# A retention block's opening with seven load buffers and W loaded last, and its convolution with four taps in one product on four groups of 32 columns

## The edit

The ring for x_n has seven buffers (both `sret` buffers join it), W's four loads follow the last tile of x_n into buffers that the ring has let go, and the matrices of the global network move into other tiles. `scale_w` is done behind the statistics, two of the four scalings behind cycle 1 of tile 0, and tile 0's attention moves into the first round of the main loop. The convolution changes its form: 16 DMAs a tile copy `xnb` within the core into `xq`, where partition group q of 32 holds 32 channels shifted by q steps, so that one contraction over 128 partitions sums four taps of 32 channels. A chunk then has four products of 32 output columns each, on the four column groups, one product of one column for the right edge of the tile, and one for the fifth tap with a diagonal matrix. The halo's right side is written by VectorE instead of GpSimd. The order of some of ScalarE's and TensorE's work in the opening follows, as does the place of three activations in the main loop; these lines are left out here.

```diff
--- before.py
+++ after.py
...
@@ -133,9 +136,12 @@
         w2b = sb("w2b", [P, NCH, 512], BF16)
         w3b = sb("w3b", [P, 4, 256], BF16)
         w4b = sb("w4b", [P, 2, P], BF16)
-        gw2b = sb("gw2b", [P, 4, 256], BF16)
-        gw3b = sb("gw3b", [P, 2, P], BF16)
-        diag = sb("diag", [P, 40, P], BF16)
+
+        diag = sb("diag", [P, 16, P], BF16)
+        taps = sb("taps", [P, 32, 32], BF16)
+        fold = sb("fold", [P, 32], F32)
+
+        xq = sb("xq", [P, 4, NCH, TT], BF16)
...
@@ -180,9 +183,18 @@
         xr = [sb(f"xr{i}", [P, NCH * TT], F32) for i in range(2)]
         pb = [e_(nc.psum_tensor(f"pb{i}", [P, 512], F32)) for i in range(8)]
-        gw1b = sv_[1][:].bitcast(BF16).rearrange("p (c m) -> p c m", c=NCH)
+
+        gw1b = pre[:].rearrange("p a b t -> p (a b t)").bitcast(BF16).rearrange("p (c m) -> p c m", c=NCH)
         vs_flat = Vs[:].rearrange("p c t -> p (c t)")
-        ring = [xr[0], xr[1], Zb, vs_flat, xn[2]]
+        ring = [xr[0], xr[1], Zb, vs_flat, xn[2], sv_[0], sv_[1]]
+
+        w_stage = [(Zb, 9), (vs_flat, 10), (sv_[0], 12), (sv_[1], 13)]
+
+        gw2b = xsum
+        gw3b = h3[0][:, :, 0:P]
+        bnst = kt[0][:, 0:48].rearrange("p (a b c) -> p a b c", a=4, b=2)
+        sd = kt[1][:, 0:NB]
+        rm = kt[1][:, NB:2 * NB]
...
@@ -292,17 +308,17 @@
             sync.dma_start(out=srb[:], in_=sr_h.broadcast_to([P, 4])).then_inc(s_small, 16)
             def ring_load(i):
-                if i >= 5:
-                    sync.wait_ge(s_z, i - 4)
-                sync.dma_start(out=ring[i % 5][:, :], in_=xr_h[i]).then_inc(s_rl[i % 5], 16)
+                if i >= 7:
+                    sync.wait_ge(s_z, i - 6)
+                sync.dma_start(out=ring[i % 7][:, :], in_=xr_h[i]).then_inc(s_rl[i % 7], 16)
             def x_load(k):
                 sync.dma_start(out=xn[k % 3][:], in_=xt[k]).then_inc(s_x[k % 3], 16)
             def w_load(i):
-                if i >= 2:
-                    sync.wait_ge(s_wc, i - 1)
-                sync.dma_start(out=sv_[i % 2][:], in_=wts_h[i]).then_inc(s_wst[i % 2], 16)
+                buf, tile = w_stage[i]
+                sync.wait_ge(s_z, tile + 1)
+                sync.dma_start(out=buf[:, :], in_=wts_h[i]).then_inc(s_wst[i], 16)
             def mr_load(k):
                 if k >= 3:
...
+            def quads(k):
+
+                if k >= 1:
+                    key = ("a", k - 1, 3)
+                    sync.wait_ge(s_full[slot[key][0]], slot[key][1] + 1)
+                    sync.wait_ge(s_halo, k)
+                else:
+                    sync.wait_ge(s_lead, 1)
+                sync.wait_ge(s_cast, k + 1)
+                for q in range(4):
+                    w = TT if q < 3 else TT - 1
+                    for r in range(4):
+                        sync.dma_start(out=xq[32 * q:32 * q + 32, r, :, 0:w],
+                                       in_=xnb[k % 2][32 * r:32 * r + 32, :, q:q + w]).then_inc(s_xq, 16)
+
             ring_load(0)
             x_load(0)
             ring_load(1)
             ring_load(2)
             x_load(1)
-            ring_load(3)
-            ring_load(4)
-            w_load(0)
-            w_load(1)
-            for i in range(5, 10):
+            for i in range(3, NT):
                 ring_load(i)
-            w_load(2)
-            ring_load(10)
-            ring_load(11)
-            w_load(3)
-            for i in range(12, NT):
-                ring_load(i)
+            for i in range(4):
+                w_load(i)
+            quads(0)
             for h in range(2):
                 sync.wait_ge(s_mrT, h + 1)
                 dst = scr[h * 4096:(h + 1) * 4096].rearrange("(j i q) -> i j q", i=4, q=32)
@@ -347,6 +371,8 @@
                     else:
                         sync.wait_ge(s_out3, k)
                     mean_spread(k + 2)
+                if k + 1 < NT:
+                    quads(k + 1)
                 if k + 3 < NT:
                     mr_load(k + 3)
                 if k == NT - 1:
@@ -372,26 +398,30 @@
             pool.affine_select(out=ident, in_=ident, pattern=[[1, P]], compare_op=ALU.is_equal, fill=0.0,
                                base=0, channel_multiplier=-1).then_inc(s_id, 1)
             pool.wait_ge(s_small, 32)
-            for i in range(40):
-                d = pool.affine_select(
+            for i in range(16):
+                c = SV_CW + 5 * (i // 2) + 3 + i % 2
+                pool.affine_select(
                     out=diag[:, i, :],
-                    in_=svec[:, SV_CW + i:SV_CW + i + 1].broadcast_to([P, P]),
+                    in_=svec[:, c:c + 1].broadcast_to([P, P]),
                     pattern=[[1, P]], compare_op=ALU.is_equal, fill=0.0,
                     base=0, channel_multiplier=-1)
-            d.then_inc(s_diag, 1)
+            pool.wait_ge(s_id, 2)
+            pool.tensor_add(out=fold[:], in0=ident[:, 0:32], in1=ident[:, 32:64]).then_inc(s_fold, 1)
+            for q in (2, 3):
+                pool.wait_ge(s_fold, q - 1)
+                pool.tensor_add(out=fold[:], in0=fold[:], in1=ident[:, 32 * q:32 * q + 32]).then_inc(s_fold, 1)
+            pool.wait_ge(s_fold, 3)
+            pool.tensor_mul(out=taps[:], in0=fold[:].unsqueeze(1).broadcast_to([P, 32, 32]),
+                            in1=svec[:, SV_C4:SV_C4 + 32].unsqueeze(2).broadcast_to([P, 32, 32])).then_inc(s_diag, 1)
...
             def halo(k):
-                if k + 1 < NT:
-                    pool.wait_ge(s_xn, k + 2)
-                    pool.tensor_copy(out=xnb[k % 2][:, :, TT + 2:TT + 4], in_=ct(xn[(k + 1) % 3])[:, :, 0:2])
-                    if k >= 1:
-                        pool.wait_ge(s_ev, 4 * k)
-                    pool.tensor_copy(out=xnb[(k + 1) % 2][:, :, 0:2],
-                                     in_=ct(xn[k % 3])[:, :, TT - 2:TT]).then_inc(s_halo, 1)
-                else:
-                    pool.wait_ge(s_ev, 4 * (k - 1))
-                    pool.memset(xnb[k % 2][:, :, TT + 2:TT + 4], 0.0).then_inc(s_halo, 1)
+                pool.wait_ge(s_xn, k + 1)
+                if k >= 1:
+                    pool.wait_ge(s_ev, 4 * k)
+                pool.tensor_copy(out=xnb[(k + 1) % 2][:, :, 0:2],
+                                 in_=ct(xn[k % 3])[:, :, TT - 2:TT]).then_inc(s_halo, 1)
             def add_x(k):
...
@@ -680,6 +710,17 @@
                     dve.tensor_mul(out=ct(xn[k % 3]), in0=ct(xn[k % 3]),
                                    in1=MR[:, TT:2 * TT].unsqueeze(1).broadcast_to([P, NCH, TT])).then_inc(s_xn, 1)
+            def right_edge(k):
+
+                if k >= 2:
+                    dve.wait_ge(s_ev, 4 * (k - 1))
+                if k + 1 < NT:
+                    dve.wait_ge(s_xn, k + 2)
+                    dve.tensor_copy(out=xnb[k % 2][:, :, TT + 2:TT + 4],
+                                    in_=ct(xn[(k + 1) % 3])[:, :, 0:2]).then_inc(s_right, 1)
+                else:
+                    dve.memset(xnb[k % 2][:, :, TT + 2:TT + 4], 0.0).then_inc(s_right, 1)
+
             def pair_sum(k):
...
@@ -858,29 +899,20 @@
             dve.tensor_sub(out=w1b[:, 2:4, :], in0=w1b[:, 2:4, :], in1=w1b[:, 6:8, :]).then_inc(s_wx, 1)
             pair_sum(0)
             stats(2)
+            normalise(1)
+            right_edge(0)
             inverse(2)
-            normalise(1)
             scan(0)
             stats(3)
-            inverse(3)
-            scale_w(0)
-            scale_w(1)
-            stats(4)
-            inverse(4)
-            turn(0)
-            stats(5)
-            inverse(5)
-            scale_w(2)
-            stats(6)
-            inverse(6)
-            scale_w(3)
-            for g in range(7, 10):
+            for g in range(4, 10):
                 stats(g)
-                inverse(g)
-            turn(1)
+                inverse(g - 1)
+                if g == 5:
+                    turn(0)
+            inverse(9)
             dve.wait_ge(s_r, len(GROUPS))
             settle(dve.tensor_mul(out=by_tile(rm), in0=stat[:, :, 0, :], in1=stat[:, :, 1, :]))
-            dve.reduce_sum(out=rmsum[:], in_=rm[:], axis=AX.X)
+            dve.reduce_sum(out=rmsum[:], in_=rm, axis=AX.X)
             dve.wait_ge(s_sv, 1)
             dve.wait_ge(s_car, 1)
             dve.wait_ge(s_z, NT)
...
@@ -888,6 +920,9 @@
             dve.wait_ge(s_full[4], slot["gz"][1] + 1)
             dve.tensor_scalar(out=gcvb[:], in0=pb[4][:, 0:8], scalar1=pb[4][:, 8:9], scalar2=float(1.0 / T),
                               op0=ALU.add, op1=ALU.mult).then_inc(s_gd, 1)
+            turn(1)
+            scale_w(0)
+            scale_w(1)
             dve.wait_ge(s_ga, 3)
             settle(dve.tensor_mul(out=tgf[:, 1:2], in0=tgf[:, 0:1], in1=srb[:, 2:3]))
             dve.tensor_scalar(out=c0col[:], in0=tgf[:, 1:2], scalar1=0.7, scalar2=0.1, op0=ALU.mult, op1=ALU.add)
@@ -895,6 +930,9 @@
             for k in range(NT):
                 cycle1(k)
+                if k == 0:
+                    scale_w(2)
```

(170 more changed lines are left out.)

8 lines of the change are left out of this document (removed).

## What the kernel has to compute

```python
xn = layernorm(x)
s_t = a * s_{t-1} + (1 - a) * xn_t               # a scan over the steps, per channel
s = S @ W.T + b + conv5(xn) + conv_b             # conv5: depthwise, five taps, padding 2
gf = sigmoid(gelu(gelu(mean_t(xn) @ g1) @ g2) @ g3)
out = xn
for _ in range(3):
    tf = sigmoid(gelu(gelu(gelu(out @ w1) @ w2) @ w3) @ w4)
    coupling = 0.1 + 2 * adaptive_range * (0.7 * gf + 0.3 * tf - 0.5)
    out = out + coupling * twist(out)            # twist: a signed permutation of channel quarters
y = x + s * silu(out)
```

## The kernel as it stood

| what | value |
|---|---|
| time, median of 3 runs | 746.95 us (746.76 to 747.53) |
| the profiled execution | 747.2 us; span of its slowest core 745.6 us (all cores 741.3 to 745.6) |
| TensorE busy | 629.3 us, 84% of the span, 5544 matmuls |
| weight loads, beside the matmuls | 522.8 us, 70% |
| VectorE busy | 599.2 us, 80% |
| ScalarE busy | 541.3 us, 73% |
| GpSimd busy | 69.8 us, 9% |
| convolution's matmuls (L1022) | 640, 92.7 us |
| W's matmuls (L1017) | 1024, 135.7 us |
| DMA | 95.48 MB, mean 128 GB/s |

### Its profile

How to read it: one execution, slowest core, us unless ns; L and a number is a source line. 1 busy time by engine, 2 the same in 40 slices (tenths; PEclk the granted TensorE clock), 3 DMA queues, 4 the chain that set the end, 5 groups by cost and what they waited for, 6 DMA issues and landing times.

```text
span 745.6 us, 16025 instructions; the slowest of 8 cores (741.3 to 745.6 us)
## 1 busy us (share of the span) xinstructions
PE 629.3 (84%) x5544; PEld 522.8 (70%) x5544; DVE 599.2 (80%) x884; ACT 541.3 (73%) x1084; POOL 69.8 (9%) x112
## 2 busy tenths in 40 slices
PE   2327565799999999999999999999999999999860
PEld 0215343578888888888888888888888888888740
DVE  1598582379898989898989898888888888887847
ACT  0016512388989898989898989797979797979561
POOL 6000000000202020202020202020202020200000
PEclk9559886799999999999999999999999999999985
DMA  8996992301555555554546454545454545440532
GB/s 143 311 271 201 289 245 81 87 16 46 84 159 82 160 85 157 82 159 86 150 86 155 88 154 88 148 94 148 95 146 96 146 94 142 91 114 9 163 58 113
DMA packets 28238, 95.48 MB, mean 128 GB/s; under 512 B 2304, under 2 KB 16640, under 8 KB 19200
## 3 DMA queue, kind: packets, MB, share of 16 engines
q0 software_dynamic: 4896, 35.13, 27.2%
q1 hardware_dynamic: 23264, 59.33, 24.7%
HBM read 67.68 MB, written 16.81 MB: 113 GB/s over the span
## 4 chain that ended last, share of the span: by engine, by line
DVE 36%; issue 26%; ACT 18%; PE 13%; DMA 5%; DVEq 1%; ACTq 0%; SPq 0%
PE pb L984 9%; ACT h L470 6%; ACT h L448 5%; DMA xr<-x_n 5%; DVE xn L801 5%; DVE bnst L628 3%; DVE pre L734 3%; DVE pre L775 3%; DVE tk L722 3%; ACT h L477 2%; ACT Us L463 2%; DVE Vs L762 2%; PE pb L998 2%; DVE pre L741 2%; DVE Zb L805 1%
## 5 line engine op out<-in xcount | busy, mean ns | idle before, releaser
L984 PE MATMUL pb<-h,w2b 128*128 128x256 bf16 x1536 | 189.1, 276 | 24.0 <-ACT h L470 14.9
L984 PEld LDWEIGHTS pb<-h,w2b 128*128 128x128 bf16 x1536 | 147.0, 99 | 59.6 <-issue 40.1
L1017 PE MATMUL pb<-svb,wtsb 128*128 128x256 bf16 x1024 | 135.7, 277 | 0.0
L1017 PEld LDWEIGHTS pb<-svb,wtsb 128*128 128x128 bf16 x1024 | 100.7, 99 | 14.5 <-issue 1.6
L470 ACT ACTIVATE h<-pre,svec_s 128x256 bf16<-128x256 f32 x256 | 109.6, 513 | 1.3 <-DVE pre L741 0.6
L477 ACT ACTIVATE h<-pb,svec_s 128x256 bf16<-128x256 f32 x192 | 82.3, 495 | 22.0 <-PE pb L984 21.2
L1022 PE MATMUL pb<-xnb,diag 128*128 128x256 bf16 x640 | 92.7, 276 | 0.0
L697 DVE TENSOR_TENSOR_SCAN scanb<-a_s,carry,xn 128x256 f32<-128x256 f32 x128 | 83.9, 728 | 0.1
L722 DVE TENSOR_SCALAR tk<-tk,c1col,c0col 128x256 f32<-128x256 f32 x48 | 19.7, 410 | 71.1 <-ACT tk L488 70.9
L1022 PEld LDWEIGHTS pb<-xnb,diag 128*128 128x128 bf16 x640 | 63.1, 99 | 8.5
L497 ACT ACTIVATE sret<-pb,bsum 128x256 f32<-128x256 f32 x128 | 51.2, 463 | 15.1 <-PE pb L1022 15.1
(11 more groups left out here) (122 smaller groups left out, 889.8 us busy)
## 6 DMA issues: line engine op xcount, KB each, us to landing
xr<-x_t POOLq DMA_DIRECT2D x15, 1024.0 KB, 9.6
y_t<-xr SPq DMA_DIRECT2D x15, 1024.0 KB, 4.1
xn<-MR SPq DMA_DIRECT2D x14, 1024.0 KB, 5.0
xn<-x_t POOLq DMA_DIRECT2D x14, 1024.0 KB, 8.9
xr<-x_n SPq DMA_DIRECT2D x7, 1024.0 KB, 21.4
sret<-w_ret_t SPq DMA_DIRECT2D x4, 1024.0 KB, 29.3
MR<-scr_stats SPq DMA_DIRECT2D x14, 256.0 KB, 7.2
xn<-x_t SPq DMA_DIRECT2D x3, 1024.0 KB, 23.4
```

Of the source, the lines that this page charges most:

```text
L984: i = pe.matmul(out=bank[:, m * TT:(m + 1) * TT], lhsT=w2b[:, cc, e * P:(e + 1) * P], rhs=h1[c == 0][:, cc, :], start=(cc == 0), stop=(cc ...
L1017: pe.matmul(out=o, lhsT=wtsb[:, c, e * P:(e + 1) * P], rhs=svb[:, c, :], start=(c == 0), stop=False)
```

## On the chip

The kernel now needs 0.57% more time.

| | before | after |
|---|---|---|
| time, median of 20 runs | 747.27 us | 752.46 us |
| ratio to before (95% interval) | | 1.0057 (1.0039 to 1.0075) |
| span of the slowest core in the profile | 745.6 us | 749.1 us |
| gate open, cycle 1 of tile 0 begins | 130.1 us | 116.8 us |
| cycle 1 of tile 0 to that of tile 1 | 37.7 us | 43.8 us |

A forecast was written before the change was run, and what follows sets the result against it. The prediction took arrivals to bound the opening and TensorE the main loop, the vector engine close behind. From 746.95 us it took 14 us for the opening and 13 us for the convolution: about 720 us, range 697 to 746.

The forecast's parts named there:

- the convolution's saving: Main loop: four taps cost one product plus loads; 0.2 us saved a chunk, at most 25 us, 13 us counted.
- The opening, forecast at 14 us net: Before cycle 1 of tile 0: gate opens some 20 us earlier, about 6 us given back, net 14 us.
- 6 us were to be given back in tile 0: Tile 0: its attention moves into the first cycle and two scalings of W follow cycle 1, about 6 us.
- seven buffers close that gap: Opening, 60 to 80 us: seven buffers for x_n close the gap of a DMA share of only 0.64.
- the statistics then end near 97 us: Opening: with W behind x_n, statistics end near 97 us; x_n's last tile had reached the vector engine at 117.13 us.
- TensorE is the bound: 280 to 680 us: TensorE, busy 389 of 400 us, sets the time; the vector engine is close behind at 355 us.
- a loop through VectorE's work at some 34.5 us: Main loop: rotation, spread, addition, normalisation, finish and the next cycle form a loop of some 34.5 us.
- The products of the opening's sums over the steps: Eight z products on four column groups, 0.86 us apart, taken as evidence that such products run together.
- The copies, forecast to eat half of a saving: Each tile: copying 2 MB in 512-byte rows while the next x is added loses half the saving; 13 us remain.
- strongest way to the slower side: Small rows delay added x by 4 us, 14 tiles lose 2 us each, opening gains only 14: 761 us; slower 0.11.

## Afterwards

### Why the prediction was wrong

The main cause: the copies that feed the four-tap products are late. There is one buffer `xq`, and they start only when the tile's last attention product is done; sixteen issues in one queue take some 15 to 16 us, the last copy lands 4 to 6.5 us later, and TensorE waits for it, 11.8 us in all in the profile. That cost 12 us: the whole change took 1.0057 of the time before, and without the copies from tile 1 on it took 0.9896, with tiles of 37.4 instead of 38.2 us. It is more than the opening's gain of 1%, which the same opening with the old convolution showed alone (738.06 us). A second buffer was not tried.

By the ratios the kernel ended some 31 us above the forecast of 720 us: 12 us are this wait, 13 us the convolution's saving, which was forecast and did not come at all, and 6 us the opening's shortfall.

- **The opening, forecast at 14 us net.** The mechanism was right and the size was off. The gate was to open 20 us earlier and 6 us were to be given back in tile 0. Given back were 6.1 us (tile 0 took 43.8 instead of 37.7 us), but the gate opened only 13.2 us earlier, at 116.8 us, and the opening alone, with the old convolution, was worth 1.0%, 7.6 us. The steps that failed were "seven buffers close that gap", the stretch with a DMA share of 0.64, and with it "the statistics then end near 97 us": the last ones began at 105.13 us. Moving W behind x_n did not make the arrivals the only limit. From 40 to 80 us VectorE was busy 38.64 of 40 us, buffers came free at its pace, and the share of 0.64 came from 40 to 60 us instead of from 60 to 80; from 80 to 100 us the DMA engines were at a share of 1.01, and VectorE waited 8.27 us for x_n.
- **"TensorE is the bound", with 389 of 400 us busy.** This step was wrong. With the shorter convolution and no copies a tile took 37.37 us, with the old convolution 37.35. Two of the rotation's additions left out on VectorE, 1.2 us with all of TensorE's work kept, made a tile 0.4 us shorter. The prediction had put a loop through VectorE's work at some 34.5 us, below the tile's 37.4; no row shows that figure. As the waits read, the period is a loop of couplings and rotation on VectorE, activations on ScalarE and the layers' products; of these only the rotation was tested, and which step sets the rest is open. Attention's products fill TensorE between the layers, and that is why it looks busy all the time. The Trainium skill ("Trainium Kernel Development and Optimization", Performance Expectations) warns of this number: matmul busy time is a bad metric for how close a kernel is to roofline, since matmuls are pipelined, and the busy share of weight loads is a good one. This case's trace agrees as far as it goes: by weight loads TensorE was busy 336 of 400 us, less than VectorE with 355, where the matmuls showed 389.
- **The convolution's saving, forecast at 0.2 us a chunk.** Mis-sized: it was 0.08 us (1.42 to 1.34 us from chunk to chunk). That four products on four column groups run together held: the four lie within 0.29 us, where one lasts 0.284. What the sum left out are the two changes, from 128 columns to 32 and back: the four began 0.10 us late behind W's products, and the next product came 0.22 us behind them, 0.11 us more than one product takes; the edge took 0.04 us more. The Trainium skill ("TensorEngine Tiling (Array Packing)", Key Properties) says that a change of the tiling mode drains the TensorEngine; the 0.10 us and 0.11 us in this trace, at the two changes, agree with it. The products of the opening's sums over the steps, which stood for the price of four column groups, follow each other without such a change. None of the 0.64 us a tile reached the time.
- **The copies, forecast to eat half of a saving.** The cost was seen, the place wrong. The forecast and its strongest way to the slower side named the added x, which the traffic does delay: with the copies issued but read by nobody, VectorE waited up to 3.3 us for x from 280 to 680 us. But that kernel took 0.9905 of the time before, 0.0007 more than the opening alone and within the noise, as VectorE waits for the layers at that point of the tile anyhow. What wasn't counted was the path from the first of the sixteen issues through the last landing to the tile's first four-tap product, 20.3 us in the tile shown, and 16.6 us from there to the next issue: 37.0 us, nearly the length of a tile, with next to no slack. Where issues or landing were slower, TensorE waited: five of the 14 later tiles took 38.3 to 40.5 us, the others 37.3 to 37.9. With eight copies instead of sixteen the wait was gone and so was the whole loss, 0.9899.

### What to carry to other kernels

A busy share near 100% does not make an engine the bound if filler work takes whatever room the real loop leaves; follow one period through the chain of waits, and see whether the product that is to be shortened stands in it. A step that adds small transfers is priced by its whole round, from the release of the buffer through all issues in the queue to the last landing and the use, and on to the next release, and this round is held against the period. When two parts come together, time them apart: here one was worth 1% and the other lost 1.6%.

### What the runs showed of the hardware

- A copy of 128 KB within the core, in 512-byte rows, took 0.62 us of its queue to issue, about as long as the issue of the 1 MB transfer that spreads the mean (0.66 us); and while x was being added, single issues took 2 to 3 us (2.33 us at 375.71). Sixteen of them took 16.08 us beside the added x, and 10.77 us in the last tile, where no x is added. So the number of issues counted here, and what ran beside them.
- Copies of 2 MB a tile raised the DMA share from 0.51 to 0.79 from 280 to 680 us. With the copies issued and unread, VectorE waited 16.0 us for the added x in that stretch, up to 3.3 us a tile, and the tiles were 0.25 us longer on average.
- Four products of 32 columns on four column groups ran side by side, within 0.29 us where one lasts 0.284 us; but set between products of 128 columns they took 0.10 us more ahead of them and 0.11 us more behind them, so that the four cost three full products' time and not one.
